# A state space sub-layer: conv pieces from the normalized input, gates in the same block, scan turned

### What does this kernel compute?

```python
zxbcdt = layernorm(x) @ W_in                  # 128 -> 256 (z) + 384 (x, B, C) + 8 (dt)
dt  = softplus(zxbcdt[..., -8:] + dt_bias)
xBC = silu(causal_depthwise_conv(zxbcdt[..., 256:640], conv_w) + conv_b)
xs, Bm, Cm = split(xBC, [256, 64, 64])
dA  = exp(-exp(A_log) * dt)
h   = h * dA_t + dt_t * x_t (outer) B_t       # each token, each head; h starts at init_states
y   = h . C_t + D * xs
y   = y * silu(z)
y   = y * rsqrt(mean(y * y) + 1e-5) * norm_w
y   = y @ W_out
x   = x + layernorm(x) + (y / sqrt(1 + y * y)) @ W_nl + b_nl
```

### What was edited?

The blocks `l3_gate_dt`, `l3_conv` and `l3_turn` become one, `l3_front`. x's pieces on TensorE are no longer projected first: GpSimd multiplies the columns of `W_in` by each tap (`taps` is loaded spread over the partitions, 2 MB), and the 16 matmuls of a piece read the normalized input, shifted. VectorE keeps its share of the taps; z's gate comes between them, with channels on partitions, and the series of softplus runs on GpSimd. In the scan, x and B are turned chunk by chunk, the results stand with channels on partitions, all decays of the state are made once, `psE` has one buffer in place of two, and gate and squares are made per chunk on GpSimd and ScalarE. `l3_out` takes squares' sums from TensorE, works in blocks of 512 tokens and holds the residual's additions (on GpSimd) and the last projection.

```diff
+def l3_front(...):                                # tensor queue
+            for n in range(NB):
+                project(n)                        # B and C only, later x's second half
+            for t in range(NT):
+                last = nc.tensor.matmul(psD[:, t * NH:(t + 1) * NH], xTp[:, PAD + t * P:PAD + (t + 1) * P], w_in[:, 640:648], start=True, stop=True)
+            for n, (c, b) in enumerate(items):    # items = [(0, 0), (0, 1), (0, 2), (0, 3), (1, 0)]
+                if n < NB:
+                    z(2 * n)
+                    z(2 * n + 1)
+                for k in range(TAPS):
+                    if k % 8 == 0:
+                        pe.wait_ge(S["wk_ready"], 2 * c + k // 8 + 1)
+                    last = nc.tensor.matmul(psC[:, n % 2, :], wk[:, c, k, :], xTp[:, k + b * BANK:k + (b + 1) * BANK], start=(k == 0), stop=(k == TAPS - 1))
+                if n == 0:
+                    for m in range(NB, 2 * NB):
+                        project(m)
+            def by_tap(i):                        # GpSimd, four times
+                c, k = i // 2, i % 2 * 8
+                weights = w_in[:, 256 + c * P:256 + (c + 1) * P]
+                G.tensor_tensor(wk[:, c, k:k + 8, :], taps[:, c, k:k + 8, :], bcast(weights.unsqueeze(1), [P, 8, P]), ALU.mult).then_inc(S["wk_ready"], 1)
...
 def l3_scan(...):                                 # tensor queue
+            def decays(q):
+                pe.wait_ge(S["aU_ready"], q + 1)
+                if q >= 1:
+                    pe.wait_ge(S["e_done"], q)
+                for i in range(2):
+                    last = nc.tensor.matmul(psE[:, i, :], after[:, :], aU[:, q % 2, HPT * i:HPT * (i + 1), :].rearrange("p h t -> p (h t)"), start=True, stop=True)
...
+                nc.tensor.matmul(psG[:, q % 2, 0:P], BC[0:NS, chunk(q)], CT[:, chunk(q)], start=True, stop=True)
+                nc.tensor.transpose(psG[:, q % 2, P:P + NS], BC[0:NS, chunk(q)], K.ident[0:NS, 0:NS]).then_inc(S["g_ready"], 1)
+                if q >= 1:
+                    pe.wait_ge(S["r_done"], q)
+                for c in range(2):
+                    nc.tensor.transpose(psX[:, c * P:(c + 1) * P], xc[c][:, chunk(q)], K.ident[:, :])
+                pe.wait_ge(S["aX_ready"], q + 1)
+                for c in range(2):
+                    last = nc.tensor.matmul(psX[:, DI + c * P:DI + (c + 1) * P], aX[:, q % 2, c * P:(c + 1) * P], K.causal_k[:, :], start=True, stop=True)
             def outputs(q):
+                for c in range(2):
+                    nc.tensor.matmul(psY[:, q % 2, c * P:(c + 1) * P], state[:, q % 2, c * HALF:(c + 1) * HALF], CT[:, chunk(q)], start=True, stop=True)
                 pe.wait_ge(S["xw_ready"], q + 1)
+                nc.tensor.matmul(psS[0:NS, 0:DI], Bt[:, q % 2, :], xw[:, q % 2, :], start=True, stop=True).then_inc(S["state_ready"], 1)
                 pe.wait_ge(S["mt_ready"], q + 1)
-                for h in range(NH):
-                    last = nc.tensor.matmul(psD[:, h * HD:(h + 1) * HD], MT[:, q % 2, h, :], xdt[:, q % 2, h * HD:(h + 1) * HD], start=True, stop=True)
+                for c in range(2):
+                    for i in range(HPT):
+                        h = HPT * c + i
+                        last = nc.tensor.matmul(psY[i * HD:(i + 1) * HD, q % 2, DI + c * P:DI + (c + 1) * P], xdt[:, q % 2, h * HD:(h + 1) * HD], MT[:, q % 2, h, :],
+                                                start=True, stop=True, tile_position=(0, i * HD))
...
 def l3_out(...):                                  # tensor queue, each block of 512 tokens
+                        last = nc.tensor.matmul(psM[:, b % 2, 2 * j:2 * j + 2], squares[:, c, t * P:(t + 1) * P], K.ones[:, 0:2], start=(c == 0), stop=(c == 1))
+                        last = nc.tensor.matmul(psY[:, b, j * D:(j + 1) * D], Yt[:, c, t * P:(t + 1) * P], wn[:, c, :], start=(c == 0), stop=(c == 1))
```

More of the change, by code:

```diff
@@ new lines, in load @@
+                sync.dma_start(taps[:, :, :, :].rearrange("p c k n -> p (c k n)"), W["l3_taps"].partition_broadcast(P)).then_inc(taps_loaded, 16)
+                sync.dma_start(skip[:, :], W["L3_attn_D"]).then_inc(scan_loaded, 16)
+                sync.dma_start(state[:, 0, :], W["L3_attn_init_states"]).then_inc(scan_loaded, 16)
+                sync.dma_start(rows[:, :], W["L3_attn_b_nl"].partition_broadcast(P)).then_inc(out_loaded, 16)
+                sync.dma_start(w_nl[:, :], W["L3_attn_W_nl"]).then_inc(out_loaded, 16)
@@ L2658, in l3_mixer @@
-            Bt = inner.sb("B_tokens", [P, NT, NS])
-            BC = inner.sb("BC", [P, T])
             CT = inner.sb("CT", [NS, T])
[L2661 to L2684, removed]
@@ L2685, in l3_mixer, with l3_front @@
-        project_add(nc, K, Z, w_nl, w_nl_loaded, X)
+            xc = [inner.sb(f"x_conv{i}", [P, T]) for i in range(3)]
+            l3_front(nc, K, dt_rows, w_loaded, xTp, w_in, taps, taps_loaded, cw, cb, conv_loaded, gate, dt, a, xc, CT, NH, NS)
+            l3_scan(nc, K, dt, a, xc, CT, gate, skip, state, scan_loaded, Yt, squares, NS, NH, HD)
+        l3_out(nc, K, Yt, squares, wo, nw, w_nl, rows, out_loaded, xn, X)
 @scoped
-def l3_gate_dt(nc, sp, K, rows, loaded, xT, w_in, gate, dt, a, NH):
+def l3_front(nc, sp, K, rows, w_loaded, xTp, w_in, taps, taps_loaded, cw, cb, conv_loaded, gate, dt, a, xc, CT, NH, NS):
@@ L2691, in l3_gate_dt @@
     SERIES = [1.0 / (2 * i + 1) for i in range(8)]
-    nexpA = sp.sb("exp_A_log", [P, NH])
+    TAPS = 16
+    PAD = TAPS - 1
+    CUT = BANK
     N = NT * NH
-    d = {n: sp.sb(n, [P, N]) for n in "raw absd u den rden z z2 acc lin pos".split()}
-    sig = sp.sb("sigmoid", [P, 2, 2, 256])
+    items = [(0, b) for b in range(NB)] + [(1, 0)]
+    nexpA = sp.sb("minus_exp_A_log", [P, NH])
+    expA = sp.sb("exp_A_log", [P, NH])
+    d = {n: sp.sb(n, [P, N]) for n in "raw absd u den rden z z2 acc_a acc_b lin pos twice".split()}
@@ L2696, in l3_gate_dt @@
+    wk = sp.sb("w_in_by_tap", [P, 2, TAPS, P])
+    xp = {c: sp.sb(f"padded{c}", [P, PAD + T]) for c in (2, 1)}
+    acc = {2: sp.sb("acc_BC", [P, 2, T]), 1: sp.sb("acc_x", [P, 2, T - CUT])}
+    sig = sp.sb("sigmoid", [P, 2, BANK])
+    sig_z = sp.sb("sigmoid_z", [P, 2, BANK])
+    psD = sp.ps("dt", [P, BANK])
+    psP = sp.ps("proj", [P, 3, BANK])
+    psC = sp.ps("conv", [P, 2, BANK])
     psZ = sp.ps("z", [P, 2, BANK])
-    psD = sp.ps("dt", [P, BANK])
-    S = {n: sp.sem(n) for n in "z_ready sig_done gate_done d_ready raw_ready abs_done u_done expA_done step".split()}
+    names = ("padded wk_ready proj_ready proj_copied d_ready raw_ready abs_done u_done expA_done den_ready rden_ready step "
+             "z_ready sigz_done gate_done conv_ready sig_done silu_done tap bc_sig bc_done x_sig c_moved").split()
@@ L2699, in l3_gate_dt, with _ @@
+    S = {n: sp.sem(n) for n in names}
+    order = [2, 1]
     with nc.Block() as block:
+        @block.sync
+        def _(sync):
+            sync.wait_ge(S["bc_done"], 1)
+            sync.dma_start(CT[:, :], xc[2][NS:P, :]).then_inc(S["c_moved"], 16)
+            sync.wait_ge(S["c_moved"], 16)
         @block.tensor
         def _(pe):
-            pe.wait_ge(loaded, 48)
-            for t in range(NT):
-                last = nc.tensor.matmul(psD[:, t * NH:(t + 1) * NH], xT[:, t * P:(t + 1) * P], w_in[:, 640:648], start=True, stop=True)
@@ L2705, in _, with project, z @@
-            last.then_inc(S["d_ready"], 1)
-            for n in range(NT // 2):
+            def project(n):
+                c, b = order[n // NB], n % NB
+                if n >= 3:
+                    pe.wait_ge(S["proj_copied"], n - 2)
+                nc.tensor.matmul(psP[:, n % 3, :], w_in[:, 256 + c * P:256 + (c + 1) * P], xTp[:, PAD + b * BANK:PAD + (b + 1) * BANK],
+                                 start=True, stop=True).then_inc(S["proj_ready"], 1)
+            def z(n):
+                c, b = n // NB, n % NB
@@ L2707, in _ @@
                 if n >= 2:
                     pe.wait_ge(S["gate_done"], n - 1)
[L2709 to L2712, removed]
+                nc.tensor.matmul(psZ[:, n % 2, :], w_in[:, c * P:(c + 1) * P], xTp[:, PAD + b * BANK:PAD + (b + 1) * BANK],
+                                 start=True, stop=True).then_inc(S["z_ready"], 1)
@@ L2718, in _ @@
+            for n in range(NB):
+                copy(n)
+            act.wait_ge(w_loaded, 48)
+            nc.scalar.activation(expA[:, :], rows[:, 1, :], ACT.Exp).then_inc(S["expA_done"], 1)
             act.wait_ge(S["raw_ready"], 1)
@@ L2721, in _ @@
             nc.scalar.activation(d["u"][:, :], d["absd"][:, :], ACT.Exp, scale=-1.0).then_inc(S["u_done"], 1)
[L2722 to L2761, removed]
@@ L2831, in _ @@
+            act.wait_ge(conv_loaded, 32)
+            for n, (c, b) in enumerate(items):
+                if n < NB:
+                    sigmoid_z(2 * n)
+                    sigmoid_z(2 * n + 1)
                 act.wait_ge(S["conv_ready"], n + 1)
@@ L2833, in _ @@
                     act.wait_ge(S["silu_done"], n - 1)
```

(291 more changed lines are left out.)

317 lines of the change are left out of this document (140 added, 177 removed).

### What does the profiler show before the change?

One profiled execution on the slowest core, in us unless ns is written; L12 is line 12 of the kernel. 1 busy time (PEld: TensorE's weight loads), 2 busy tenths in 40 slices (PEclk: granted clock), 3 DMA queues, 4 the chain that ended last, 5 costly groups with the idle time before them and its releaser, 6 DMA issues. The chain is left out here.

```text
span 3934.1 us, 52898 instructions
## 1 busy us (share of the span) xinstructions
PE 3289.1 (84%) x19821; PEld 1802.6 (46%) x19821; DVE 2430.3 (62%) x4087; ACT 1753.1 (45%) x3035; POOL 1679.1 (43%) x1274
## 2 busy tenths in 40 slices
PE   5999999999969789589979985664787786895898
PEld 3333333333323688532233334554474574354566
DVE  6776667666555789742135447998775764766211
ACT  2223233323335567478942227773573663112332
POOL 3455555655653678542224433443631531351000
PEclk9999999999989899799989997887898897966899
DMA  1000000000000000000010000000001000000100
GB/s 42 1 1 1 1 1 1 1 1 1 1 25 1 1 2 1 2 4 2 2 52 0 0 0 17 1 1 34 1 1 40 1 7 6 6 1 2 44 1 11
DMA packets 23371, 31.22 MB, mean 8 GB/s; under 512 B 9514, under 2 KB 19476, under 8 KB 22292
## 3 DMA queue, kind: packets, MB, share of 16 engines
q1 hardware_dynamic: 23124, 27.92, 2.2%
HBM read 26.15 MB, written 1.05 MB: 7 GB/s over the span
## 5 line engine op out<-in xcount | busy, mean ns | idle before, releaser
L492 ACT ACTIVATE prob<-ring 128x1024 f32<-128x1024 f32 (+1 forms) x320 | 287.1, 897 | 670.9 <-PE ring L389 670.9
L557 POOL TENSOR_TENSOR prob<-prob 128x1024 f32<-128x1024 f32 (+3 forms) x240 | 467.2, 1947 | 261.4 <-PE outs L405 153.7
L649 DVE TENSOR_REDUCE bank_max<-ring 128x2 f32<-128x1024 f32 (+1 forms) x320 | 337.9, 1062 | 120.4 <-PE ring L450 114.4
L386 PE MATMUL ring<-q,k 64*128 64x512 f32 (+3 forms) x1280 | 314.6, 569 | 2.9 <-DVE bank_max L649 2.9
L405 PE MATMUL outs<-prob,v 128*64 128x512 f32 (+3 forms) x1280 | 306.0, 557 | 3.3 <-POOL prob L586 2.7
L1424 ACT ACTIVATE prob<-scores 128x1024 f32<-128x1024 f32 (+3 forms) x320 | 266.2, 895 | 42.6 <-PE scores L1365 42.5
L1122 PE MATMUL weights<-diag_rz,picked 128*128 128x128 f32 x2048 | 241.9, 279 | 39.7 <-ACT diag_rz L1032 23.5
L1004 POOL TENSOR_TENSOR all_sums<-sim_tile 128x1024 f32<-128x1024 f32 x128 | 247.9, 1967 | 60.2 <-DVE picked L1088 36.0
L2012 PE MATMUL y<-wo,prod 128*128 128x128 f32 x1024 | 172.6, 347 | 109.2 <-DVE prod L2112 109.2
L1122 PEld LDWEIGHTS weights<-diag_rz,picked 128*128 128x128 f32 x2048 | 235.8, 194 | 44.7 <-ACT diag_rz L1032 23.9
L2012 PEld LDWEIGHTS y<-wo,prod 128*128 128x128 f32 x1024 | 166.5, 259 | 133.9 <-DVE prod L2112 133.9
(11 more groups left out here) (507 smaller groups left out, 7403.7 us busy)
## 6 DMA issues: line engine op xcount, KB each, us to landing
rope_tables<-const_xpos SPq DMA_DIRECT2D x2, 2048.0 KB, 7.2
w_all<-in_L_ffn_W SPq DMA_DIRECT2D x2, 2048.0 KB, 11.4
w_all<-in_L_ffn_Wd SPq DMA_DIRECT2D x1, 1728.0 KB, 14.8
w_all<-in_L_ffn_Wg SPq DMA_DIRECT2D x1, 1584.0 KB, 7.1
w_all<-in_L_ffn_Wu SPq DMA_DIRECT2D x1, 1584.0 KB, 11.0
wqkv<-in_L_ffn_wqkv SPq DMA_DIRECT2D x2, 768.0 KB, 9.5
X<-in_L_attn_resid_pre SPq DMA_DIRECT2D x1, 1024.0 KB, 4.8
wq<-in_L_ffn_w_q SPq DMA_DIRECT2D x1, 1024.0 KB, 7.1
```

The lines of the kernel that those rows point to most:

```text
L386: nc.tensor.matmul(ps[:, h * BANK:h * BANK + w], k32[r, p % 2, k * P:(k + 1) * P], q32[r, p % 2, cols], start=True, stop=False)
L492: nc.scalar.activation(prob[:, n % PROBS, :].rearrange(two, h=2)[:, :, 0:w], ring(("qk", n)).rearrange(two, h=2)[:, :, 0:w], ACT.Exp).then ...
L557: nc.gpsimd.tensor_tensor(to, to, prob[:, n % PROBS, :].rearrange(two, h=2)[:, :, 0:w], ALU.add).then_inc(S["summed"], 1)
L649: nc.vector.tensor_reduce(bmax[:, :, t, j], both[:, :, 0:w], axis=AX_X, op=ALU.max).then_inc(S["dve_used"], 1)
```

### How fast was the old version?

| what | us |
|---|---|
| median of 3 runs (3930.27 to 3944.08) | 3933.69 |
| the profiled execution, its own time | 3935.81 |
| the profiled execution, span of the trace | 3934.1 |
| PE busy over the span | 3289.1 (84%) |
| DVE busy over the span | 2430.3 (62%) |
| ACT busy over the span | 1753.1 (45%) |
| POOL busy over the span | 1679.1 (43%) |
| the sub-layer: its first load to the last addition to X | 3296.1 to 3644.9 |

### What happened to the run time?

Faster: a run takes 2.8% less time than it did.

The kernel after takes 3828.2 us (median of 4 executions, 3822.87 the lowest) beside 3936.85 us before: ratio 0.972, 95% interval 0.9701 to 0.974, so 109 us less. One execution of 16332.52 us was disturbed and is left out of the ratio; without it the median is 3823.79 us. The forecast was 3860 us with 3835 us as the lower bound: the direction was right, the gain larger than the range.

A forecast was written before the change was run, and what follows sets the result against it. Stages run one after another with all engines meeting between, so a stage's saving comes off whole. Front 20, turn 11, scan 14, gate product 7.6 and output 22 sum to 75 us less: 3860 us, range 3835 to 3892 us.

The forecast's parts named there:

- the term for the scan: Scan: TensorE sets the pace, half the stretch at the low clock; about 7.8 us a chunk, 125 us, 14 less.
- The front's term: Gates, convolution and turn: one block bound by TensorE, 97 us, 20 us less; the turn's 11.30 us goes into the scan.
- z and dt: Front block: these matmuls take TensorE 18.82 us, after the convolution's 70.6 us.
- the tail behind TensorE: End of the front block: about 2 us left after TensorE's 97 us.
- The output's term: Output, additions and projection: in blocks, with the additions on GpSimd beside them, 38 us, 22 less.
- The strongest way to the other side: Scan: new chain idles TensorE at the low clock; 14 us a chunk, about 3958 us; 0.03 for slower overall.

### Why was the prediction right in direction and short in size?

- The main cause of the measured outcome: of the 109 us, the largest part, 49 us, came from the scan and its gate product (146.6 us to 97.7 us), and the cause of most of that is TensorE's granted clock, which rose from a mean of 0.69 to 0.95 over the stage. In the old scan a chunk took 5.85 us at the high level and 10.88 us at the low one, and others lay between. Sixteen chunks at 5.85 us and about 6 us of start and end would make 100 us in place of 139 us, an estimate from these rows. With the products within a chunk alone put into the new form (which leaves the scan's output in another layout than the rest expects), the old scan took 99.9 us and the kernel 3890.63 us in place of 3940.94 us.

- It is the clock, not the length of the products. With 128-column weights and 128 moving columns for each head, as many passes as before one after another and none side by side (the output is again another), the old scan still went from 139.0 to 103.8 us at a clock of 0.97; so the clock alone gave it 35 us. With four useless matmuls a chunk added to the otherwise unchanged old scan, it went to 118.8 us at 0.96.

- The step that failed is the term for the scan: "about 7.8 us a chunk, 125 us in all, 14 less". It measured 5.65 us a chunk and 97.7 us in all. The prediction had read that TensorE set the pace only because half of the stretch was at the low level, which was right. But it priced neither level: its 7.8 us, for which it gives no working, lies between the 5.85 us and the 10.88 us of the old scan, as if the clock went on swinging, and it has no term for the new form of the products. They took 0.65 us in place of 1.97 us at the high level, and the clock stayed at 1.00 from chunk to chunk in the middle of the scan.

- The Trainium skill states, in "TensorEngine Tiling (Array Packing)", Key Properties, that different tiles can load weights and multiply in parallel. The trace agrees: 16 passes with a mean of 279 ns each end within 0.65 us, and the same number one after another takes 1.97 us.

- The new order of the scan matters for two things. It takes in the turn and the gate product, 18.9 us of blocks before, without lengthening the scan: 97.7 us with them, where the old order with the new products took 99.9 us without. And it lifts the clock by itself: with the old products put back into it, the clock was 0.91 and the scan 112.6 us, 15 us more than the 97.7 us and still far below the 157.9 us that scan, turn and gate product took before. So either change alone, the new products or the new order, brings the clock up, and the gain cannot be given to one of them. Of these, 11 us are the products' length: as many passes in the turned form, one after another, took 109.0 us at 0.95.

- The front's term held nearly: gates, convolution and turn went from 130.6 to 93.6 us, where 31 us less were forecast and 37.0 us came. TensorE sets the end there, as forecast (87.96 of 93.60 us busy), and the convolution's matmuls took 69.3 us beside 70.6 us; but z and dt, priced at the 18.82 us that they took in a block of their own at a clock of 0.68, took 11.2 us, and the tail behind TensorE was about 5.5 us where 2 us were forecast. The two errors partly cancel.

- The output's term held too: 61.9 to 36.5 us, 25.4 us less where 22 were forecast. No run takes this term apart.

- The strongest way to the other side did not come. It said that the chain from turned x over GpSimd and VectorE to the state would idle TensorE and hold it at the low clock, at 14 us a chunk. TensorE does idle in the new scan, 27.51 us busy in 30.00 us, because VectorE at 29.40 us sets the pace; the clock stayed at 1.00 all the same.

- What stays open: which property of the old scan's mix holds the clock down. Its thin products (128 by 128 weights for 32 moving columns) are not enough: with them the clock was 0.91 in the new order and 0.96 in the old order with useless matmuls added. Nor does the new form keep every fall away: in the old order it left the mean at 0.89, with stretches of 10 us at 0.83. What the new order adds (turned tiles, spread sums) and what it drops (sums of 8 columns) was not run apart.

### What carries over to other kernels?

Where a stage runs on TensorE at a granted clock between the levels, price it at each level apart and ask which one the changed mix of matmuls will get; a mean carried over from before hides the largest term. Small float32 products with the wide operand as weights and 32 columns moving were worth turning round here, so that the short side becomes the weights and the long side moves: turning alone made no pass shorter but gave the old scan 35 us by the clock, and heads side by side brought a chunk's products from 1.97 us to 0.65 us. A cheap test whether a stage suffers from the clock is to add useless matmuls to it: if it gets faster, as here from 139.0 us to 118.8 us, it does; if it doesn't, nothing is shown.

### What did the runs show of the hardware that was not expected?

Records that show TensorE busy without a gap do not mean that the high clock is granted: between 3478 and 3498 us of the kernel before it was busy 20.00 of 20.00 us at 0.50 (the ends of matmuls are modelled in these records). The Trainium skill says in "TensorE: Matmul & The Clock Gate", What's actually happening, that throttled is the default state and that activity releases the throttle. The rows agree in part: the same stage with 18.5 us more of matmuls ran at 0.96 in place of 0.69. But those 20 us, with no gap in the records, stayed throttled, and no row here shows what counts as activity.
